# Twelve products of the unit matrix before the degree matmuls of row 5, and the last load of adjacency row 5 in two loads

**Profiler page.** How to read it: one execution, slowest core, us unless ns; L and a number is a source line. 1 busy time by engine, 2 the same in 40 slices (tenths; PEclk the granted TensorE clock), 3 DMA queues, 4 the chain that set the end, 5 groups by cost and what they waited for, 6 DMA issues and landing times.

```text
span 350.0 us, 4680 instructions; the slowest of 8 cores (345.3 to 350.0 us)
## 1 busy us (share of the span) xinstructions
PE 319.2 (91%) x1132; PEld 193.1 (55%) x1132; DVE 247.3 (71%) x419; ACT 147.9 (42%) x352; POOL 2.8 (1%) x20
## 2 busy tenths in 40 slices
PE   5993678892999699999999999999999999999997
PEld 2882434371445465555574856663664566766664
DVE  0379757968778878837998896938952989984441
ACT  3431230030303023030307935475699598789600
POOL 3000000000000000000000000000000000000000
PEclk9996669897699879999999999999999999999999
DMA  6999999999999999896979746599992020100000
GB/s 177 314 331 345 329 346 332 340 336 319 345 346 337 343 306 305 252 302 232 358 257 285 212 153 249 172 289 308 335 352 76 30 64 30 32 1 0 0 2 30
DMA packets 19385, 80.25 MB, mean 229 GB/s; under 512 B 2080, under 2 KB 2848, under 8 KB 13344
## 3 DMA queue, kind: packets, MB, share of 16 engines
q1 hardware_dynamic: 18352, 78.91, 67.8%
q10 hardware_dynamic: 1008, 1.05, 1.7%
HBM read 79.69 MB, written 0.26 MB: 228 GB/s over the span
## 4 chain that ended last, share of the span: by engine, by line
PE 61%; DMA 22%; DVE 9%; SPq 4%; issue 3%; DVEq 0%
PE bank L554 26%; DMA store<-adj_cells 22%; PE bank L559 12%; PE bank L634 7%; PE bank L573 6%; DVE row_part L863 5%; SPq L468 3%; PE bank L624 2%; PE bank L601 2%; PE bank L615 2%; DVE own_sum L941 1%; PE bank L536 1%; PE bank L645 1%; SPq L446 1%; DVE row_part L884 1%
## 5 line engine op out<-in xcount | busy, mean ns | idle before, releaser
L554 PE MATMUL bank<-store,support 128*128 128x512 f32 x308 | 148.1, 626 | 2.9 <-DMA store<-adj_cells 2.9
L554 PEld LDWEIGHTS bank<-store,support 128*128 128x128 f32 x308 | 61.2, 203 | 68.4 <-issue 67.2
L863 DVE TENSOR_TENSOR row_part<-row_part,store 128x1024 f32<-128x1024 f32 x46 | 56.3, 1225 | 24.6 <-DMA store<-adj_cells 21.3
L559 PE MATMUL bank<-store,support 128*128 128x256 f32 x280 | 68.7, 395 | 3.9 <-ACT support L718 3.9
L559 PEld LDWEIGHTS bank<-store,support 128*128 128x128 f32 x280 | 55.0, 198 | 20.7 <-issue 14.0
L695 ACT ACTIVATE degree<-bank 128x2 f32<-128x2 f32 (+1 forms) x15 | 2.6, 171 | 143.4 <-PE bank L536 143.4
L573 PE MATMUL bank<-store,support 128*128 128x512 f32 x64 | 28.4, 592 | 0.0
L634 PE MATMUL bank<-store 128*128 128x512 f32 x56 | 25.0, 593 | 0.0
L925 DVE TENSOR_TENSOR store<-store 128x1024 f32<-128x1024 f32 x16 | 19.4, 1221 | 7.9 <-ACT store L734 7.9
L912 DVE TENSOR_TENSOR store<-store 128x1024 f32<-128x1024 f32 (+3 forms) x26 | 21.7, 835 | 2.7
L941 DVE TENSOR_TENSOR own_sum<-own_sum,store 128x512 f32<-128x512 f32 x30 | 20.7, 690 | 3.0 <-DVE own_sum L941 0.5
(11 more groups left out here) (98 smaller groups left out, 288.6 us busy)
## 6 DMA issues: line engine op xcount, KB each, us to landing
store<-adj_cells SPq DMA_DIRECT2D x39, 1024.0 KB, 23.7
store<-adj_cells SPq DMA_DIRECT2D x22, 512.0 KB, 9.8
store<-adj_own SPq DMA_DIRECT2D x8, 1024.0 KB, 7.9
store<-adj_cells SPq DMA_DIRECT2D x31, 256.0 KB, 11.0
store<-adj_cells SPq DMA_DIRECT2D x8, 768.0 KB, 17.1
store<-x_turned SPq DMA_DIRECT2D x8, 256.0 KB, 6.2
store<-x_tiles SPq DMA_DIRECT2D x5, 256.0 KB, 2.5
store<-x_tiles ACTq DMA_DIRECT2D x3, 256.0 KB, 8.5
```

The source lines that it names most:

```text
L554: last = pe.matmul(bank[j][:, :].rearrange("p (h w) -> p h w", w=W), support[:, k, 0:D], cut, start=first, stop=False, skip_group_check=True)
L559: last = pe.matmul(bank[j][:, half], support[:, k, 0:D], store[:, slot, a, :], start=first and n == 0, stop=False, skip_group_check=True)
L863: add = dve.tensor_tensor(pair, pair, c[:, at:at + 2], ALU.add)
```

**Starting point.**

| what | us |
|---|---|
| median of 3 runs | 356.05 (354.54, 356.05, 359.24) |
| span of the profiled execution, slowest core (core 7) | 350.0 |
| spans of the eight cores | 345.3 to 350.0 |
| mean granted TensorE clock, core 7 / core 6 (the shortest span) | 0.941 / 0.965 |
| TensorE matmul busy | 319.2 (91%) |
| VectorE busy | 247.3 (71%) |
| ScalarE busy | 147.9 (42%) |
| adjacency products, the two costliest lines (L554, L559) | 148.1 and 68.7 |
| degree matmuls (L536): busy / idle before them | 9.1 / 14.6 |
| chain that ended last, by engine | PE 61%, DMA 22%, DVE 9% |
| bytes moved by DMA | 80.25 MB, mean 229 GB/s |

**Reference program.**

```python
def L0(input, adj, weight, bias):
    a = adj + eye(4096)
    d = rsqrt(sum(a, axis=1))
    adj_norm = d[:, None] * a * d[None, :]
    return adj_norm @ (input @ weight) + bias

def L1(z, dist_matrix, W, B):
    msg = z @ W + B
    sens = exp(-(1 / dist_matrix - 1) ** 2 / 0.5)
    return where(dist_matrix < 1, sens, 0) @ msg

h = maximum(layernorm(x), 0)
x = x + L0(h, adj, weight0, bias0)      # x: 4096 x 128, float32
h = maximum(layernorm(x), 0)
x = x + L1(h, adj, W, B)
```

**Change tried.** In front of the degree matmuls of row 5, TensorE multiplies the 128 x 128 unit matrix with itself twelve times, into columns 128 to 255 of the bank that holds the degrees; nothing reads them. The list of loads cuts the last load of row 5, which has four cells, in two loads of two cells. The slots of the loads are placed again by `place`, which knows of the divided load and not of the twelve products.

```diff
+TAIL, TAIL_ROWS = 2, (5,)
 ROW0_FROM = 1
+FILLERS = {5: 12}
...
+    def parted(row):
+
+        last = row[-1].cells
+        return row[:-1] + [Load("row", last[:-TAIL]), Load("row", last[-TAIL:])] if len(last) > TAIL else row
+
     loads = groups("row", 0, 0, PAIRS)
     for s in range(STEPS):
         if s + 1 < STEPS:
             row, (at, count) = groups("row", s + 1, s, PAIRS), HEADS[s]
             head = min(s + 2 + count, STEPS)
-            loads += row[:at] + groups("column", s, s + 2, head) + row[at:] + groups("column", s, head, STEPS)
+            first, rest = row[:at], row[at:]
+            if s + 1 in TAIL_ROWS:
+                first, rest = (first, parted(rest)) if rest else (parted(first), rest)
+            loads += first + groups("column", s, s + 2, head) + rest + groups("column", s, head, STEPS)
...
+            def keep_clock(count):
+
+                for _ in range(count):
+                    pe.matmul(bank[DEG_BANK][:, P:2 * P], ident[:, :], ident[:, :], start=True, stop=True)
+
             for item in work[:len(work) - OTHER * (PAIRS - STEPS)]:
                 if item[0] == "degree":
+                    keep_clock(FILLERS.get(item[1], 0))
                     degree_sums(item[1])
```

**Estimate beforehand.** TensorE was taken as busy nearly to the end, after idling and a clock drop at row 5. The gain was 3.4 - 0.2 - 0.1 = 3.1 us, mostly lasting, giving 353.2 us, range 350.2 to 357.0.

**Effect.** New time over old: 1.0117, so slower.

| | kernel before | with the change |
|---|---|---|
| median of 6 runs each, us | 355.52 (354.07 to 359.24) | 359.62 (358.21 to 360.8) |
| span of the profiled execution, slowest core, us | 350.0 | 357.9 |
| spans of the eight cores, us | 345.3 to 350.0 | 351.7 to 357.9 |

The ratio of the change to the kernel before is 1.0117, with a 95% interval of 1.0087 to 1.0148. The kernel became slower by 1.2%, some 4 us, where 353.2 us and a small gain were forecast.

What follows compares the result with a forecast made beforehand.

Steps and rivals of the forecast that it cites:

- the divided load acts only at row 5: At row 5's sum: the divided load takes one of two 1.27 us additions out of the path behind the landing.
- the way to the other side: Later loads get other slots with later releases, TensorE waits for transfers, about 364 us; slower by over 2% had chance 0.04.
- most of it should last: From row 6 TensorE is busy nearly to the end, so most of the 3.1 us gain should last.
- The drop of the clock: Behind row 5's sum, clock 0.55 between 120 and 125 us; degree matmuls and next two products lose 3.4 us.
- 0.1 for row 6: At row 6: TensorE arrives at about 133.4, the row's sum ends at 133.46, so hardly any wait; 0.1 us subtracted.
- the other cores gain less but end earlier: On the other cores: those with a milder clock drop gain less, but they end earlier; no size given.
- The twelve products: Before row 5's degree matmuls: 2.8 us, from 118.2 to 121.0, ending 0.2 us behind the degree matmuls' old start.
- The divided load's own worth: At row 5's sum: one 1.27 us addition less gives nothing more, as TensorE is still in its fillers.

**Why the prediction was wrong.**

**The main cause.** The change is slower because the divided load makes the build-time placement give other slots to the loads after it. Four cells of column 6, which are summed after row 7, come to slots 2 to 5. Slots 2 and 3 are needed by the first of the eight pieces in which the core's own 512 rows are loaded. So that piece's load is issued at 150.3 to 152.4 us instead of 141.8 to 144.8. The queue issues in order and holds row 8's loads behind it, and between 148 and 152 us the DMA moves 0 to 37 GB/s a core instead of 293 to 385. TensorE waits 2.3 to 5.0 us for the piece, and on seven of eight cores the eight matmuls behind the wait take 5.4 to 5.8 us instead of 3.6. The stretch from row 7's degree matmuls to row 8's grows from 15.9 to 22.2 us (median of the cores). The kernel before with nothing changed but this load issued late, at 149.3 to 151.4 us, is 1.42% slower. The change with those cells kept out of the piece's slots is level with before (0.9996), and so are both parts of the change with every slot of the kernel before (0.9996). How much the held-back loads of row 8 add to the wait for the piece was not measured apart.

**The step that failed: that the divided load acts only at row 5.** The prediction's sum has no term for what the divided load does behind row 5. The new slots were named as the way to the other side and priced at about 364 us, with a chance of only 0.04 for a loss of over 2%. The mechanism was that one; the time came at 359.6, between that and the forecast 353.2. What was missing was a look at what each load that shares slots with others waits for. The list of loads goes through a program that places all later ones again, and the own piece waits for the last holder of four particular slots. That could have been read from the placement and not from the trace around row 5.

**The step "most of it should last", that TensorE is busy nearly to the end.** A busy engine was taken for one that has slack in its transfers. In the kernel before, core 0 had a wait of 0.3 us for one of its own pieces already. On core 7 the first piece was issued at 144.81; with that core's median of 7.9 us from issue to landing it should have landed about 2 us before its use at 154.66 (an estimate, as the core's eight pieces took 6.0 to 13.7 us). A 7 us later issue had no room there.

**The drop of the clock: right in kind, too large in size.** The prediction read 3.4 us from the slowest core and took most of it as gain, with 0.2 us off for the products and 0.1 for row 6. From row 5's degree matmuls to row 6's, the eight cores of the kernel before took 12.56 to 15.75 us, and only two of them about 15.7; the median was 14.26. With the twelve products alone all eight took 12.49 to 12.99. So in these two executions the median core got back 1.7 us, and the kernel kept 1.1 us (0.9969). How large the drop is differs between executions too: the kernel before with the late own piece, which is the same up to 140 us, took 15.67 us in the median over this stretch. The term for the clock, 3.4 us, was the worst core's draw. The sentence that the other cores gain less but end earlier didn't help: core 0 had ended only 0.7 us before core 7 and had 14.26 us in that stretch. Part of the gain is also lost again later. On the slowest core of the kernel with the products alone TensorE waits 0.97 us for another own piece at 185.5 us, and row 9's degree matmuls to row 10's take 14.4 us there instead of 12.5.

**The twelve products: right in size, short of the sum on most cores.** They were estimated at 2.8 us and took 2.84. The prediction had them end 0.2 us behind the sum of row 5. That held for the slowest core of before, whose wait of 2.64 us was the shortest of the eight (the others waited up to 3.70). With the products alone TensorE still waited 0.36 to 1.29 us for the sum on six cores.

**The divided load's own worth: not nothing, but nothing that lasts.** The prediction said that an addition less ahead of the sum gives nothing, as TensorE is still in its products. It does bring the degree matmuls of row 5 forward: from row 4's to row 5's the median core took 15.1 to 15.6 us in the four kernels with a divided load and 15.9 to 16.2 in the three without. The kernel does not keep it. Both parts together with the old slots are at 0.9996 (0.9977 to 1.0015) and the products alone at 0.9969 (0.9958 to 0.9979). The medians are 0.7 us apart, 10 runs each, and the intervals just touch, so a small cost of the divided load is likely but not shown beyond doubt. The stretch from row 5 to row 6 took 13.15 us with both against 12.57 with the products alone, and from row 7 to row 8 16.80 against 15.92. With both, five of the eight cores waited 0.16 to 0.61 us for a load of cells at about 131.4, and four waited 0.19 to 1.88 us for cells at 161.8 to 163.6; with the products alone no core waited for cells at either place. TensorE came to these cells before their transfers had landed. Whether the extra load or the earlier row sum brings these waits wasn't tried.

**What to carry to other kernels.**

Where a program places buffers from a list of transfers, a change of one list entry can change every later wait. Compare for each transfer which slot, product and sum it waits for, before and after, and above all for the few large loads whose slots have many former holders. A queue that issues in order makes one late release a stop of everything behind it, and this turned about 7 us of late issue into 4 to 5 us of kernel time. The worth of a repaired clock drop is to be read from all cores and from more than one execution, and not from the slowest core of one, and dead work that keeps the clock is best tried without any other edit.

**What the runs showed of the hardware.**

The same idle time had different effects. In the kernel before, core 6 waited 3.48 us for row 5's sum and its clock stayed full, and core 7 waited 2.64 us and dropped. Here is core 6 (TensorE's timeline):

```profile
120.09 0.58 PE L536 MATMUL bank<-ones,row_sum 128*128 128x1 f32 x4 [3.48 <-DVE row_sum L894]
120.52 1.97 PE L559 MATMUL bank<-store,support 128*128 128x256 f32 x8
122.33 1.88 PE L554 MATMUL bank<-store,support 128*128 128x512 f32 x4
```

On core 7 the same degree matmuls took 0.98 us instead of 0.58, and the two products 3.76 and 2.92 us instead of 1.97 and 1.88. Nor did a shorter gap spare the clock: in the kernel with the divided load alone, core 7 waited only 1.84 us for the same sum and had 0.66 as its clock from 120 to 125 us, with 3.08 us for the eight matmuls behind, and core 1 waited 2.21 us and kept 1.00. So the length of the single gap did not decide it. The two levels are 1.2 and 2.4 GHz, a granted clock of 0.50 and 1.00; windows that span a change of level show values between. The Trainium skill, "TensorE: Matmul & The Clock Gate", section "What's actually happening", says that the array's clock is either at 1.2 or at 2.4 GHz, lower after idleness, and that where the change falls varies from run to run; the traces agree on the lower clock behind idle time. The kernel before had it on seven of eight cores, in unequal length, and not on the eighth, and the same stretch of code took 14.26 us in the median of the cores in one execution and 15.67 in another.

On core 0 of the kernel with the products alone, the 24 recorded matmuls of 128 columns took 2.68 us from their first start (118.50) to the start of what follows (121.18), 111.7 ns each with the clock at 1.00. The four of 512 columns before them took 1.72 us from start to start (116.78 to 118.50), 430 ns each. The Trainium skill, same page, section "Wait — 56ns, not 53.3ns?", states 55.6 and 215.7 ns from start to start at that clock. Each recorded matmul of float32 took twice that here.
